# The first unit of a window-attention layer opened inside the feed-forward of the layer ahead

**Profile.** One profiled execution on the slowest core, in us unless ns is written; L12 is line 12 of the kernel. 1 busy time (PEld: TensorE's weight loads), 2 busy tenths in 40 slices (PEclk: granted clock), 3 DMA queues, 4 the chain that ended last, 5 costly groups with the idle time before them and its releaser, 6 DMA issues. The chain is left out here.

```text
span 4610.5 us, 117054 instructions
## 1 busy us (share of the span) xinstructions
PE 4030.1 (87%) x42352; PEld 3106.3 (67%) x42352; DVE 3777.2 (82%) x7533; ACT 2589.8 (56%) x4120; POOL 2029.8 (44%) x1420
## 2 busy tenths in 40 slices
PE   5998988989989989948858769989899899899898
PEld 4876867857858758615535558678588587586685
DVE  7988979979979979845325289899799799798897
ACT  4755746747747647512422457567477476475574
POOL 5644536635536446320010056355366354464452
PEclk9999999999999999977878989999999999999999
DMA  1111111111111101140030011111111111111111
GB/s 59 25 40 23 24 43 21 25 36 25 27 34 27 38 23 25 19 97 1 1 82 2 8 41 26 36 26 24 39 24 25 35 26 38 24 25 40 22 25 24
DMA packets 436100, 138.98 MB, mean 30 GB/s; under 512 B 413008, under 2 KB 419152, under 8 KB 433872
## 3 DMA queue, kind: packets, MB, share of 16 engines
q1 hardware_dynamic: 434608, 131.33, 13.2%
q10 hardware_dynamic: 1152, 3.15, 0.3%
HBM read 38.72 MB, written 1.05 MB: 9 GB/s over the span
## 5 line engine op out<-in xcount | busy, mean ns | idle before, releaser
L801 POOL TENSOR_TENSOR pool<-pool 128x512 f32<-128x512 f32 x768 | 1177.8, 1563 | 1158.7 <-DVE pool L900 1158.7
L470 PE MATMUL psum<-squares,pool 128*128 128x128 f32 x3072 | 703.0, 276 | 59.6 <-POOL pool L805 35.2
L472 PE MATMUL psum<-squares,pool 128*128 128x128 f32 x3072 | 694.9, 274 | 0.0
L715 ACT ACTIVATE pool<-psum 128x1024 f32<-128x1024 f32 x384 | 394.1, 1026 | 441.3 <-PE psum L515 441.3
L513 PE MATMUL psum<-wqkv_hi,xs_lo 128*128 128x512 f32 x1152 | 519.3, 451 | 114.1 <-DVE pool L900 44.8
L504 PE MATMUL psum<-pool 128*64 128x128 f32 x6144 | 539.8, 290 | 28.8 <-DMA pool<-pool 28.6
L676 ACT COPY pool<-psum 64x512 f32<-64x512 f32 x768 | 447.6, 583 | 206.3 <-PE psum L472 201.0
L889 DVE TENSOR_REDUCE pool<-pool 128x16 f32<-128x1024 f32 x384 | 451.5, 1211 | 102.1 <-ACT pool L715 101.4
L470 PEld LDWEIGHTS psum<-squares,pool 128*128 128x128 f32 x3072 | 430.8, 140 | 128.1 <-issue 48.9
L514 PE MATMUL psum<-wqkv_lo,xs_hi 128*128 128x512 f32 x1152 | 467.0, 405 | 0.0
L515 PE MATMUL psum<-wqkv_hi,xs_hi 128*128 128x512 f32 x1152 | 465.9, 404 | 0.0
(11 more groups left out here) (167 smaller groups left out, 7804.0 us busy)
## 6 DMA issues: line engine op xcount, KB each, us to landing
pool<-pool SPq DMA_DIRECT2D x768, 64.0 KB
pool<-pool SPq DMA_DIRECT2D x192, 128.0 KB, 2.4
pool<-in_wqkv SPq DMA_DIRECT2D x12, 1536.0 KB, 6.1
k_st<-turn_st SPq DMA_DIRECT2D x8, 1536.0 KB, 21.9
pool<-in_wo SPq DMA_DIRECT2D x12, 512.0 KB, 3.6
pool<-in_w SPq DMA_DIRECT2D x12, 341.0 KB, 3.0
pool<-in_w SPq DMA_DIRECT2D x12, 192.0 KB, 2.9
rotary<-in_rotary SPq DMA_DIRECT2D x2, 1024.0 KB, 5.3
```

Source lines behind the costliest of these rows:

```text
L470: pe.matmul(o, by_cos[:, p // 2, 2 * c:2 * c + 2, :], ident, start=True, stop=False, is_transpose=True)
L472: last = pe.matmul(o, by_sin[:, p // 2, 2 * c:2 * c + 2, :], ident, start=False, stop=True, is_transpose=True)
L801: last = g.tensor_tensor(by_sin[:, q, :, hd * r:hd * r + hd], qn[:, q, :, hd * (1 - r):hd * (2 - r)], tab, ALU.mult)
```

**Timings so far.**

- time, median of 3: 4602.41 us (4593.22 to 4614.95)
- profiled execution, its own time: 4612.28 us
- span in the profile: 4610.5 us
- TensorE busy: 4030.1 us (87%)
- VectorE busy: 3777.2 us (82%)
- ScalarE busy: 2589.8 us (56%)
- GpSimd busy: 2029.8 us (44%)
- mean granted TensorE clock: 0.955 of full speed

**Task.**

```python
def attn_layer(x, Wqkv, qs, ksc, Wo):
    qkv = x @ Wqkv                       # 128 -> 3 * 1024, 16 heads of 64
    q, k, v = jnp.split(qkv, 3, -1)
    q = l2norm(q) * qs
    k = l2norm(k) * ksc
    q = q * cos * scale + rotate_half(q) * sin * scale
    k = k * cos * inv + rotate_half(k) * sin * inv
    out = local_attention(q, k, v)       # windows of 32, each looks at itself and the one before
    return out @ Wo
def ffn_layer(x, g, bln, W1, b1, W2, b2):
    xn = (x - mu) / jnp.sqrt(var + 1e-05) * g + bln
    a, gate = jnp.split(xn @ W1 + b1, 2, -1)          # 2 * 341
    return a * jax.nn.gelu(gate, approximate=False) @ W2 + b2
for i in range(DEPTH):                                # DEPTH = 6
    x = attn_layer(shift_tokens(x), ...) + x
    x = ffn_layer(shift_tokens(x), ...) + x
...
x = x + 0.5 * window_stack(layernorm(x))
x = x + global_attention(layernorm(x))
x = x + 0.5 * window_stack(layernorm(x))
```

**Patch.** The first unit's q and k projections, half of its v projection, its norms, its normalised values and its query cosine are written into feed-forward chunks 2 and 3 of the layer ahead; the second unit's q and k projections and their squares stand behind chunk 3, ahead of the loop's end. Chunks 2 and 3 then use one pair of PSUM banks for the hidden pieces, so each piece's `up` waits for the piece before. The order in chunks 0 and 1 is written out anew: `up(0, 0)` and `variance(1)` come ahead of the values of unit 14, and VectorE takes `centre(1)` and `hidden(0, 0)` inside its softmax work of unit 15. The rounding of the weights is cut into 3 and 6 pieces, the scaling of the tables into 4. The three rounds of four units are written out. The loop over layers runs five times, and the sixth layer is written behind it, without an opening. In the diff, parts that only move are left out.

```diff
         def mean_bank(c):
-            return 3 if c else 0
+            return (0, 3, 4, 4)[c]
 
         def var_bank(c):
             return 4 if c else 1
         def spread_bank(c):
             return 4 if c else 2
 
-        def down_bank(c):
-            return 5 if c + 1 < CHUNKS else 7
+        def up_bank(c, j):
+            return 6 if c > 1 else 2 * (j % 2)
+
+        DOWN_BANK = 5
...
             def round_weights(copy, layer):
-                copy(wqkv_hi[:], wqkv).then_inc(w_hi, 1)
+                for n in range(3):
+                    cols = slice(INNER * n, INNER * n + INNER)
+                    last = copy(wqkv_hi[:, cols], wqkv[:, cols])
+                last.then_inc(w_hi, 1)
 
             def rest_of_weights(g, layer):
                 g.wait_ge(w_hi, done(layer))
                 plain(g)
-                g.tensor_tensor(wqkv_lo[:], wqkv, wqkv_hi[:], ALU.subtract).then_inc(w_split, 1)
+                for n in range(6):
+                    cols = slice(CHUNK * n, CHUNK * n + CHUNK)
+                    last = g.tensor_tensor(wqkv_lo[:, cols], wqkv[:, cols], wqkv_hi[:, cols], ALU.subtract)
+                last.then_inc(w_split, 1)
 
             def tables(eng, layer):
 
                 eng.wait_ge(cos_ready, done(layer * UNITS - 1))
                 eng.wait_ge(k_cos_ready, done(layer * UNITS - 1))
                 eng.wait_ge(sin_ready, done(layer * UNITS - 1, 2, 1))
-                eng.tensor_tensor(turn.rearrange("p t a e -> p t (a e)"),
-                                  rotary[:].rearrange("p t a e -> p t (a e)"),
-                                  scales.unsqueeze(1).broadcast_to([P, NT, 4 * DH]),
-                                  ALU.mult).then_inc(turn_ready, 1)
+                for n in range(0, NT, 2):
+                    last = eng.tensor_tensor(turn[:, n:n + 2].rearrange("p t a e -> p t (a e)"),
+                                             rotary[:, n:n + 2].rearrange("p t a e -> p t (a e)"),
+                                             scales.unsqueeze(1).broadcast_to([P, 2, 4 * DH]), ALU.mult)
+                last.then_inc(turn_ready, 1)
...
-            def attention(eng, step):
-
-
-                for k in range(3):
+            def attention(eng, step, first=0):
+
+
+                for k in range(first, 3):
                     step(0, k, lambda d, k=k: k - d >= 0)
-                with eng.Fori(0, 3) as i:
+                for i in range(3):
                     for k in range(3, 7):
                         step(i, k, lambda d: True)
                 step(3, 3, lambda d: d >= 0)
+
+            def layers(eng, layer):
+
+
+                with eng.Fori(0, DEPTH - 1) as l:
+                    layer(l, True)
+                layer(DEPTH - 1, False)
...
+                    def qk_products(U, k, parts=range(4)):
+
+                        pe.wait_ge(lo_ready, done(U))
+                        for j in parts:
+                            if j % 2 == 0:
+                                pe.wait_ge(qn_ready, done(U - 1, 2, j // 2))
+                            last = three_passes(bank(j), k, slice(512 * j, 512 * j + 512))
+                            if j % 2:
+                                last.then_inc(qk_ready, 1)
+
+                    def v_products(U, k, parts, alone):
+
+                        pe.wait_ge(lo_ready, done(U))
+                        pe.wait_ge(s_taken, done(U - 2))
+                        if alone:
+                            pe.wait_ge(v_out, done(U - 1))
+                        for j in parts:
+                            last = three_passes(bank(4 + j), k, slice(2 * INNER + 512 * j,
+                                                                      2 * INNER + 512 * j + 512))
+                        if 1 in parts:
+                            last.then_inc(v_ready, 1)
+
+                    def open_first(l, part):
+
+                        if part == 0:
+                            pe.wait_ge(w_split, done(l + L0))
+                        qk_products((l + L0) * UNITS, 0, (2 * part, 2 * part + 1))
+
+                    def open_v(l):
+
+                        v_products((l + L0) * UNITS, 0, (0,), True)
+
+                    def open_second(l):
+
+                        qk_products((l + L0) * UNITS + 1, 1)
+
+                    def layer(l, more_layers):
...
+                            if k == 1:
+
+                                def rest_of_v():
+                                    pe.wait_ge(x_ready, done(C0 - 1))
+                                    v_products(U0, 0, (1,), False)
+
+                                turned_scores(U0, 0, 0, True, middle=rest_of_v,
+                                              between=lambda: v_products(U, 1, range(2), True))
+                                return
...
+                            if c > 1:
+                                pe.wait_ge(hid_ready, done(C, NF, j - 1))
+                            else:
+                                pe.wait_ge(hid_ready, done(C, NF, j - 2))
...
                         spread(0)
+                        pe.wait_ge(w_ffn, (l + L0 + 1) * 48)
+                        mean(1)
+                        up(0, 0)
+                        variance(1)
                         values(W0, 3, 2)
-                        pe.wait_ge(w_ffn, (l + L0 + 1) * 48)
-                        for c in range(CHUNKS):
-                            more = c + 1 < CHUNKS
-                            if more:
-                                mean(c + 1)
-                            up(c, 0)
-                            if c < 2:
-                                output(W0, 2 + c)
-                            if more:
-                                variance(c + 1)
-                            up(c, 1)
-                            up(c, 2)
-                            down(c, (0,))
-                            if more:
-                                spread(c + 1)
-                            down(c, range(1, NF - 1))
-                            if c == 0:
-                                values(W0, 3, 3)
-                            down(c, (NF - 1,))
+                        up(0, 1)
+                        spread(1)
+                        up(0, 2)
+                        output(W0, 2)
+                        down(0, (0, 1, 2))
+
+                        mean(2)
+                        up(1, 0)
+                        values(W0, 3, 3)
+                        up(1, 1)
+                        variance(2)
+                        up(1, 2)
+                        output(W0, 3)
+                        down(1, (0,))
+                        spread(2)
+                        down(1, (1, 2))
+
+                        mean(3)
+                        up(2, 0)
+                        if more_layers:
+                            pe.wait_ge(hid_ready, done(C0 + 1, NF, NF - 1))
+                            open_first(l + 1, 0)
+                        variance(3)
+                        up(2, 1)
+                        down(2, (0,))
+                        if more_layers:
+                            open_first(l + 1, 1)
+                        up(2, 2)
+                        down(2, (1,))
+                        spread(3)
+                        down(2, (2,))
+
+                        up(3, 0)
+                        if more_layers:
+                            pe.wait_ge(xn_ready, done(C0 + 3))
+                            open_v(l + 1)
+                        up(3, 1)
+                        down(3, (0,))
+                        up(3, 2)
+                        down(3, (1, 2))
+                        if more_layers:
+                            open_second(l + 1)
+
+                    open_first(0, 0)
+                    open_first(0, 1)
+                    open_v(0)
+                    open_second(0)
+                    layers(pe, layer)
...
+                        a.wait_ge(w_ffn, (l + L0 + 1) * 48)
+                        squares_of(1)
+                        gelu(0, 0)
                         products(last - 1)
-                        a.wait_ge(w_ffn, (l + L0 + 1) * 48)
-                        for c in range(CHUNKS):
-                            if c + 1 < CHUNKS:
-                                squares_of(c + 1)
-                            for j in range(NF):
-                                C = C0 + c
-                                a.wait_ge(w1_ready, done(C, NF, j))
-                                a.wait_ge(hid_ready, done(C, NF, j - 2))
-                                m = FP[j]
-                                a.activation(gel[j % 2][0:m, :], bank(2 * (j % 2) + 1)[0:m, :], ACT.Gelu,
-                                             bias=vec[0:m, NF + j:NF + j + 1]).then_inc(gel_ready, 1)
-                                if c == 0 and j == 1:
-                                    diagonal(last)
-                            if c == 0:
-                                products(last)
+                        gelu(0, 1)
```

(206 more changed lines are left out.)

59 lines of the change are left out of this document (25 added, 34 removed).

**Effect.** About level: a run takes 0.37% less time than it did.

The changed kernel takes 4587.9 us (median of 20, 4571.59 to 4601.43) against 4601.7 us before (median of 20): ratio 0.9963, 95% interval 0.9952 to 0.9975. It is 0.4% faster, 14 us by the medians, where 2.4% and 109 us were forecast.

The account below looks back on a forecast made before the run. Between chunk 3 and the running units no engine was taken to bound the kernel, but a dependent chain. 10 x (3.5 - 9) - 12 x 4.5 = -109 us gave 4493 us, 2.4% faster, range 4430 to 4565.

Parts of the forecast that it names:

- Step 1: Boundary after chunk 2: the first unit's chain moves into chunk 3, 9 us less at each of ten inner boundaries.
- Step 2: Late feed-forward, chunk 2: twelve projection passes add 2.8 us, the single pair of banks about 0.7, plus 3.5 us.
- Step 3: Chunks 0 and 1: VectorE's 2.80 us wait for the first GELU goes, part of 4.5 us in each of twelve layers.
- Step 4: Chunks 0 and 1: most of about 3.5 us holding one small instruction during table scaling goes, within the same 4.5 us.
- Step 5: The loop written out: priced at nothing.
- The risk on the other side: Single pair of banks serialises chunks 2 and 3, VectorE's opening delays pieces, engines await code: 15 us a layer, near 4650; slower 0.06.

**Why the prediction was wrong.**

**The main cause.** The change did what it was made for at the boundary between layers, and lost most of it two chunks earlier. The stretch of the feed-forward from the first normalised chunk to the end of chunk 1 grew from 35.9 to 39.9 us in the mean of the ten inner layers (those with another layer behind them in their stack), where the prediction had it shrink by 4.5. That is 8.6 us a layer and 86 us over the ten.

The forecast was -109 us; the medians are 14 us apart and the two profiled executions 30, by which the miss is 79. Beside the 86, the other stages of the ten inner layers came out 16 us better than forecast (-71 against -55). The feed-forwards of the two sixth layers, the last of each stack, which share the new order and the single pair of banks but open no unit, took 6.4 us more each instead of 4.5 less, 22 us worse. The rest of the kernel, which was not forecast, was 12 us shorter; most of it lies between the stacks, where traces of kernels with the same code there take 966 to 977 us, so it is in good part scatter.

In the stretch that grew, two parts of the change did it:

- *The order.* With nearly all of GpSimd's work on the next weights left out of both kernels, the stretch took 31.8 us in the kernel before and 34.1 in the changed one. In chunk 1 the sixteen heads' values of the last attention unit and one projection now stand ahead of the variance of chunk 2 on TensorE, and VectorE stands 3.85 us before its chain of small steps. In chunk 0 the first GELU now comes so early that ScalarE's table load of 1.28 us, which waits for TensorE in the inner layers, is in the way: 17.99 us, where it takes 17.11 in the sixth layers. In three of the ten layers TensorE also runs at a lower granted clock in chunk 0: 0.84 over the 22 us around it in one where that chunk took 19.11 us, where it takes 17.99 at a clock of 1.00. Why only in these is open. With the old order put back and the rest of the change kept, the stretch fell from 39.9 to 38.1 us and the kernel took 0.9913 of the time before instead of 0.9963.
- *GpSimd's hold on VectorE.* Leaving the rounding and scaling out cut this stretch by 5.8 us in the new kernel and by 4.0 in the old. It costs more in the new one because it ends later. The new order takes the subtraction of chunk 1's mean and a hidden piece of chunk 0, with its wait for a GELU, inside the last unit's softmax (0.60 + 0.79 + 0.67 us); the transfers of that softmax's result, and the load of the next weights queued behind them, come later, and GpSimd begins 18.3 us after the first normalised chunk instead of 16.2 (means of ten layers: 18.9 and 16.3, and 16.3 again with the old order back). And its pieces take 14.3 us where the whole instructions take 12.9. VectorE's chain in chunk 1 is let go when GpSimd is done, in the first layer at 334.6 us in the changed kernel and at 334.9 in the one before, though the new kernel had been 3.7 us ahead at the start of the stretch.

**Step 1, the opening fills chunk 3: 9 us less at each inner boundary.** Right, mechanism and size. From chunk 2's result to the second unit's reduction the mean fell from 25.57 to 16.17 us, and with the opening alone moved behind chunk 3, the single pair of banks kept, it took 25.44 and the kernel 1.9% longer. Behind it 0.7 us was given back before the fourth unit's reduction: VectorE waits 5.51 us for the first unit's scores in the changed kernel.

**Step 2, chunk 2 pays 3.5 us: 2.8 for the projections, 0.7 for the single pair of banks.** Near in size, 2.57 measured, but by luck, for both parts were wrong. The projections were priced at 2.8 us because TensorE looked full there (19.59 of 20 us busy). They cost 0.6: with the opening moved behind chunk 3, chunk 2 still took 12.96 us against 11.02 before. Once the single pair of banks makes each `up` wait for a GELU and a hidden piece, TensorE has gaps (0.56 and 0.85 us in chunk 2 of the first layer, with the opening moved away), and the projections fill them. With the opening behind chunk 3 the other 1.9 us stays, against 0.7 forecast; the pair of banks is what differs there from before, but it was not undone by itself. In the sixth layers, where no opening hides anything, chunk 2 took 13.02 us for 11.02 and chunk 3 11.91 for 7.99: 12 us over the two layers for which the forecast had no term.

**Step 3, the wait for the first GELU goes: part of 4.5 us a layer.** This step failed. The 2.80 us are gone from where they stood; the wait that is left there is 0.79 us. VectorE stands instead 2.99 us for the last GELU of chunk 0, 1.37 before, and 3.85 us for TensorE in chunk 1, 0.20 before. The sixth layers show it without any hold by GpSimd: the stretch took 31.8 us before and 32.3 after. A wait of one engine is a gain only if what follows is ready sooner; here the same work of the last units had to be done by TensorE all the same, and it went in front of something that VectorE needs.

**Step 4, pieces end the hold of about 3.5 us: most of the same 4.5 us.** This step failed outright. The hold was 4.06 - 0.17 = 3.9 us, and it was counted for twelve layers, though the sixth layers have none. One small instruction of 4.06 us became five of 0.94 to 1.20. When each step needs the one before it, and each meets another piece, the chain gets a step further per piece and no more. In all, what the small steps took beyond their usual 0.17 us adds up to 54.4 us in the trace after and 40.7 before. The pieces put into the kernel before made it 0.18% slower (1.0001 to 1.0036), and the whole instructions put back into the new one took it to 0.9910. The Trainium skill, "SBUF — State Buffer", section "Who interferes with whom", says that the port pair which VectorE and GpSimd share is an exclusive lock, and that a VectorE instruction with two SBUF inputs contends with a GpSimd instruction that reads SBUF. This case's traces agree: with GpSimd's instructions whole in the changed kernel, one 128x4 `tensor_tensor` took 4.38 us and ended at 333.10, beside a table instruction of 4.52 us that ended at 333.08; beside pieces of 1.24 us the steps took 1.19. They also agree with its sentence that a VectorE instruction with at most one SBUF input, outside the two-port modes, does not contend: the subtraction of chunk 2's mean reads one input from PSUM and took 0.69 us in the middle of GpSimd's work, as it does without that work.

**Step 5, the written-out rounds cost nothing.** No loss shows: from unit 3 to unit 15 a layer takes 189.30 us against 190.28. The rounds were not put back by themselves, so that this 1 us is theirs stays open.

**The risk on the other side** was seen in the banks of chunks 2 and 3, VectorE's opening between the hidden pieces and the loop's code. The banks' part came true in the sixth layers, at 5.9 us each, and in chunk 2 of the inner ones; the main loss was none of these. Both causes of it stood in the diff: a softmax taken apart in chunk 0, and work of GpSimd that gets longer and starts later.

**What to carry to other kernels.**

Where a change moves work out of one stage, cost the stage that takes it as closely as the one that is relieved: list what now stands ahead of each instruction on which another engine waits. A chain of small dependent VectorE steps beside GpSimd was let go here when GpSimd was done, so cutting GpSimd's instructions only made it later; what is left to try, and was not tried here by itself, is to move that work away from the chain or to start it sooner. Count a cost in every layer that pays it, also in those that have no share in the gain, as the last layer of each stack here. When something in the order is delayed, follow it through the queue: a late softmax made a transfer late, which made a load late, which made GpSimd late, which held VectorE.

**What the runs showed of the hardware.**

- The three whole instructions of GpSimd (2.75, 5.63 and 4.52 us) became 3.01, 6.33 and 4.94 in 3, 6 and 4 pieces: 0.13 to 0.14 us more for each added piece, with VectorE busy beside them.
- A VectorE `scalar_tensor_tensor` of 128x4 with both inputs in SBUF was held as well, 1.19 us in place of 0.16, like `tensor_tensor` (4.38) and `tensor_scalar` (4.06).
- The hold costs TensorE's clock too: over chunk 1 of the first layer the granted clock was 0.86 in the changed kernel and 1.00 with GpSimd's work left out. TensorE waited 4.18 us for VectorE in the changed kernel, and its granted clock over the 12 us that hold this wait and what follows was 0.72, with 1.00 in the 15 us before and the 12 us after, between its levels of 1.2 and 2.4 GHz. This is the row of busy times by stretch of the changed kernel (length, then PE, PEld, DVE, ACT, POOL, clock, DMA share, GB/s):

```profile
316.00:331.00 15.00, 15.00 (x117) 9.76 (x116) 8.16 (x14) 4.27 (x9) 10.63 (x11) 1.00 0.19 77
331.00:343.00 12.00, 7.82 (x16) 3.33 (x16) 9.20 (x19) 0.00 (x0) 4.03 (x4) 0.72 0.13 44
343.00:355.00 12.00, 12.00 (x41) 6.41 (x39) 6.63 (x22) 4.96 (x8) 0.41 (x1) 1.00 0.00 1
```

TensorE is busy all the time in the stretches on both sides and 7.82 of 12 us in between.
